# Softmax maxima and attention outputs turned by VectorE and transfers instead of TensorE transposes, keys fetched one transfer at a time

### What is the reference?

```python
x = x + _L0_attn_ref(_layernorm(x), ...)
x = x + _L0_ffn_ref(_layernorm(x), ...)      # 12 experts, 3 per token
x = x + _L1_attn_ref(_layernorm(x), ...)     # the stage of the change
x = x + _L1_ffn_ref(_layernorm(x), ...)      # 8 experts, 2 per token, and a shared one

def _L1_attn_ref(query, kv_k, kv_v, Wq, Wo):
    Q = (query @ Wq.T).reshape(B, QL, HEADS, HEAD_DIM)
    K = kv_k.reshape(KV, HEADS, HEAD_DIM); V = kv_v.reshape(KV, HEADS, HEAD_DIM)
    scores = jnp.einsum('bqhd,khd->bhqk', Q, K) * SCALE
    attn = jax.nn.softmax(scores, axis=-1)
    out = jnp.einsum('bhqk,khd->bqhd', attn, V).reshape(B, QL, HIDDEN)
    return out @ Wo.T
```

### What does the change do?

The negative maxima are split by VectorE as they stand, turned by VectorE in blocks of 32 x 32, stored to DRAM and loaded from there as rows. The outputs aren't turned any more: the sums are folded by transfers from four rows to 128 partitions, VectorE takes the reciprocals, transfers spread them over the rows of each head by way of DRAM, GpSimd multiplies, and transfers pack the products into `aT`, which lies in `acc`, in the form in which the output projection reads them. Only the last batch still turns its outputs on TensorE, there and back. The keys of the next group are fetched with each transfer waiting for the one before. The max units of a batch end four key tiles before the next batch and not three, six of them run ahead of the first batch and not five, and a front has five units instead of seven; the first front begins four tiles before the last batch.

```diff
+            bc = sb("bc", [P, S], F32, l1)
+            sums = sb("sums", [P, HG * S // P], F32, l1)
+            recs = nc.dram_tensor("reciprocals", [HG, S], F32).ap()
...
+            mparts = sb("mparts", [P, 2, QP, NP * TB], F32R, l1)
+            mrows = sb("mrows", [P, QP * HG * TB], F32, l1)
+            maxima = nc.dram_tensor("maxima", [2, QP, NP * S], F32).ap()
...
+            def load_keys_in_turn(sp, i, g, done, before):
+
+                n = before
+                for r in range(2):
+                    for s in range(SIDE):
+                        sp.wait_ge(done, 16 * n)
+                        src = kparts[K_PART[s]].rearrange("(q a r) c -> a r q c", a=2, r=DH)[r, :, g * NP:(g + 1) * NP, :]
+                        sp.dma_start(f32(kst[i][r * HALF + s * DH:r * HALF + (s + 1) * DH]), src).then_inc(done, 16)
+                        n += 1
+                sp.wait_ge(done, 16 * n)
...
-            def load_maxima(sp, i):
+            def store_maxima(sp, B):
+                sp.wait_ge(rows_ready, B + 1)
+                sp.dma_start(maxima.rearrange("r s (n q j) -> q (r s n) j", q=4, j=32), mrows[:]).then_inc(rows_out, 16)
+
+            def load_maxima(sp, B):
+                sp.wait_ge(rows_out, 16 * (B + 1))
                 for r in range(2):
-                    for s in range(QP):
-                        row = r * HALF + SIDE * DH + s
-                        sp.dma_start(f32(qst[i][row:row + 1]).rearrange("o h s -> o (h s)"),
-                                     f32(mrow[r * NP * TB:(r + 1) * NP * TB, s, :])).then_inc(rows_in, 16)
+                    row = r * HALF + SIDE * DH
+                    sp.dma_start(f32(qst[B % NB][row:row + QP]).rearrange("s h c -> s (h c)"), maxima[r]).then_inc(rows_in, 16)
...
+            def max_high(dve, B):
+                dve.wait_ge(max_done, B + 1)
+                nc.vector.tensor_copy(mparts[:, :, 0], mneg[:].rearrange("p (r n) -> p r n", r=2)).then_inc(high_done, 1)
+
+            def max_low(dve, B):
+                dve.wait_ge(high_done, B + 1)
+                nc.vector.tensor_tensor(mparts[:, :, 1], mneg[:].rearrange("p (r n) -> p r n", r=2), f32(mparts[:, :, 0]), ALU.subtract
+                                        ).then_inc(low_done, 1)
+
+            def max_turned(dve, B):
+                dve.wait_ge(low_done, B + 1)
+                if B:
+                    dve.wait_ge(rows_out, 16 * B)
+                nc.vector.transpose(mrows[:], f32(mparts[:]).rearrange("p r s n -> p (r s n)")).then_inc(rows_ready, 1)
...
-            FRONTS = [[0, 1, 3, 4, 7, 8, 10], [5, 6, 9, 11, 14, 15, 17], [13, 16, 18, 19, 22, 23, 26]]
-            AHEAD = 3
+            aT = acc[:].rearrange("p t d -> p (t d)").rearrange("p (b k s) -> p b k s", b=NB, k=KD)
+
+
+            FRONTS = [[-4, -3, -1, 0, 1], [2, 3, 6, 7, 9], [11, 12, 15, 16, 18]]
+            AHEAD = 4
...
-                    plan[(B + 1) * NKT - AHEAD].append(("turn_max", B + 1, 0))
-                    plan[(B + 1) * NKT + 2].append(("turn_out", B, 0))
...
-            EARLY = 5
+            EARLY = 6
             plan = schedule()
-            first = [("turn_max", 0, 0)] + [("max", 1, u) for u in range(EARLY)]
-            tail = ("turn_out", BATCHES - 1, 0)
-            flat = first + [e for ev in plan for e in ev] + [tail]
-
-
-            by_act = [e[0] in ("turn_max", "turn_out") and e is not tail for e in flat]
-            nth_taken = [by_act[:n + 1].count(by_act[n]) for n in range(len(flat))]
-
-            stage_in, score_mm, exp_done, value_mm, sums_taken, unit_mm, unit_taken, unit_act, mrow_act, outs_ready, out_done, late_in = \
-                l1_sems("stage_in score_mm exp_done value_mm sums_taken unit_mm unit_taken unit_act mrow_act outs_ready "
-                                  "out_done late_in")
+            first = [("max", 1, u) for u in range(EARLY)]
+            tail = [("turn_out", BATCHES - 1, 0), ("turn_back", BATCHES - 1, 0)]
...
+            def fold_sums(sp, B):
+
+                sp.wait_ge(sums_taken, B + 1)
+                for j in range(HG):
+                    sp.dma_start(sums[32 * j:32 * (j + 1), :], osb[32 * j + DH:32 * j + DH + 1, :].rearrange("o (n c) -> o n c", n=32)
+                                 ).then_inc(sums_in, 16)
+
+            def spread_recs(sp, B):
+
+                sp.wait_ge(rec_done, B + 1)
+                sp.dma_start(recs.rearrange("j (n c) -> (j n) c", n=32), sums[:]).then_inc(recs_out, 16)
+                sp.wait_ge(recs_out, 16 * (B + 1))
+                for j in range(HG):
+                    sp.dma_start(bc[32 * j:32 * j + DH, :], recs[j:j + 1, :].to_broadcast([DH, S])).then_inc(spread_in, 16)
+
+            def pack(sp, B):
+
+                g, i = divmod(B, NB)
+                sp.wait_ge(out_done, B + 1)
+                for j in range(HG):
+                    row = (g % 2) * HG * DH + j * DH
+                    sp.dma_start(aT[row:row + DH, i, g // 2, :], osb[32 * j:32 * j + DH, :]).then_inc(packed, 16)
...
+                        if B == BATCHES - 1:
+                            store_rows(sp, 0, NB)
+                        if B:
+                            fold_sums(sp, B - 1)
...
-                                load_keys(sp, (g + 1) % 2, g + 1, stage_in)
+                                load_keys_in_turn(sp, (g + 1) % 2, g + 1, stage_in, 2 + 2 * SIDE * g)
...
+                            spread_recs(sp, B - 1)
+                            pack(sp, B - 1)
                         if B + 1 < BATCHES:
-                            sp.wait_ge(rows_ready, B + 2)
-                            load_maxima(sp, (B + 1) % NB)
-                            sp.wait_ge(rows_in, 16 * 2 * QP * (B + 2))
+                            store_maxima(sp, B + 1)
+                            load_maxima(sp, B + 1)
+                            sp.wait_ge(rows_in, 16 * 2 * (B + 2))
...
-                        pool.wait_ge(outs_ready, B + 1)
-                        g, i = divmod(B, NB)
-                        nc.gpsimd.tensor_tensor(out_rows(g, i), turned.rearrange("p (t h c) -> p t h c", t=TB, h=HG)[:, :, :, 0:DH],
-                                                orec[:].unsqueeze(3).to_broadcast([P, TB, HG, DH]), ALU.mult).then_inc(out_done, 1)
-                    for b in range(NB - 1):
-                        norm_pool(pool, NB + b, main)
+                        if B == BATCHES - 2:
+                            norm_pool(pool, NB, main)
+                            norm_pool(pool, NB + 1, main)
+                        pool.wait_ge(spread_in, 16 * HG * (B + 1))
+                        nc.gpsimd.tensor_tensor(osb[:], osb[:], bc[:], ALU.mult).then_inc(out_done, 1)
...
                             if n == 0:
-                                pe.wait_ge(out_done, BATCHES - NB + b + 1)
-                            for t in range(TB):
-                                mm = nc.tensor.transpose(ps[:, bank, t * P:(t + 1) * P], acc[:, TB * b + t, n * P:(n + 1) * P], ident[:])
+                                pe.wait_ge(packed, 16 * HG * (BATCHES - NB + b + 1))
+                            for t in range(2 * n, 2 * n + 2):
+                                for k in range(KD):
+                                    mm = nc.tensor.matmul(ps[:, bank, (t % 2) * D:(t % 2 + 1) * D], aT[:, b, k, t * P:(t + 1) * P],
+                                                          wot[:, k, :], start=(k == 0), stop=(k == KD - 1))
...
-                        elif kind == "turn_max":
-                            pe.wait_ge(max_done, i + 1)
-                            mm = nc.tensor.transpose(ps[0:HG * TB, base, 0:P], mneg[:], ident[:])
-                        else:
+                        elif kind == "turn_out":
                             pe.wait_ge(sums_taken, i + 1)
                             for t in range(TB):
                                 mm = nc.tensor.transpose(ps[:, base, t * P:(t + 1) * P], osb[:, t * P:(t + 1) * P], ident[:])
+                        else:
+                            for t in range(TB):
+                                mm = nc.tensor.transpose(ps[:, base, t * P:(t + 1) * P], bc[:, t * P:(t + 1) * P], ident[:])
...
-                    take_units(first)
...
+                            if B > 1:
+                                act.wait_ge(packed, 16 * HG * (B - 1))
...
+                                max_high(dve, i)
+                                max_low(dve, i)
+                                max_turned(dve, i)
...
+                            rows = slice((NG - 1) % 2 * HG * DH, (NG - 1) % 2 * HG * DH + HG * DH)
+                            nc.vector.tensor_copy(aT[rows, NB - 1, (NG - 1) // 2, :], ps[rows, base, :]).then_inc(unit_taken, 1)
...
-                    def rest_of_maxima(B):
-
-                        dve.wait_ge(unit_act, nth_taken[flat.index(("turn_max", B, 0))])
-                        dve.wait_ge(mrow_act, B + 1)
```

(126 more changed lines are left out.)

40 lines of the change are left out of this document (18 added, 22 removed).

### What does the profiler show before the change?

One profiled execution on the slowest core, in us unless ns is written; L12 is line 12 of the kernel. 1 busy time (PEld: TensorE's weight loads), 2 busy tenths in 40 slices (PEclk: granted clock), 3 DMA queues, 4 the chain that ended last, 5 costly groups with the idle time before them and its releaser, 6 DMA issues. The chain is left out here.

```text
span 2189.4 us, 40251 instructions
## 1 busy us (share of the span) xinstructions
PE 1993.1 (91%) x16004; PEld 1007.3 (46%) x16004; DVE 1561.9 (71%) x1931; ACT 1356.3 (62%) x2694; POOL 261.6 (12%) x279
## 2 busy tenths in 40 slices
PE   6793999996478999999999999999999999998995
PEld 3553889995123333333333333333333333456773
DVE  3436212223588999999999999999999999522554
ACT  1220444441014888888888888888888888874321
POOL 0000434430310000000000000000000000001373
PEclk9895999996666999999999999999999999999998
DMA  4201667774555100006101006000002000001135
GB/s 143 78 14 60 206 219 256 258 222 143 104 71 67 12 10 14 13 2 71 14 1 14 14 1 72 14 1 14 14 1 82 1 1 2 11 21 37 36 102 167
DMA packets 151931, 141.47 MB, mean 65 GB/s; under 512 B 76698, under 2 KB 124294, under 8 KB 150982
## 3 DMA queue, kind: packets, MB, share of 16 engines
q1 hardware_dynamic: 142342, 113.24, 22.0%
q0 software_dynamic: 9408, 25.70, 3.6%
HBM read 106.40 MB, written 31.72 MB: 63 GB/s over the span
## 5 line engine op out<-in xcount | busy, mean ns | idle before, releaser
L1031 DVE TENSOR_REDUCE maxp<-banks 128x2 f32<-128x1024 f32 x1024 | 1241.3, 1224 | 53.1 <-PE banks L1025 52.2
L1489 ACT ACTIVATE pring<-banks 128x512 f32<-128x512 f32 x2048 | 1108.1, 597 | 180.9 <-PE banks L1356 67.9
L1370 PE MATMUL banks<-pring,vcur 128*17 128x256 f32 x8192 | 638.8, 387 | 6.9 <-ACT osb L1483 4.0
L1356 PE MATMUL banks<-qst,kst 50*128 50x512 f32 x2048 | 509.0, 496 | 2.7 <-DMA qst<-mrow 1.4
L1025 PE MATMUL banks<-kst,qst 50*128 50x512 f32 x2048 | 433.3, 421 | 27.0 <-DVE maxp L1031 24.0
L1356 PEld LDWEIGHTS banks<-qst,kst 50*128 50x128 f32 x2048 | 192.1, 184 | 427.6 <-ACT pring L1489 410.2
L1370 PEld LDWEIGHTS banks<-pring,vcur 128*17 128x17 f32 x8192 | 139.9, 95 | 362.9 <-issue 187.5
L1025 PEld LDWEIGHTS banks<-kst,qst 50*128 50x128 f32 x2048 | 199.5, 192 | 74.2 <-DVE maxp L1031 67.0
L773 ACT ACTIVATE hT<-banks,b 128x128 f32<-128x128 f32 x295 | 108.4, 368 | 187.7 <-PE banks L704 172.6
L911 DVE TENSOR_SCALAR yo<-banks,wblock 128x256 f32<-128x256 f32 x59 | 28.5, 483 | 224.4 <-PE banks L713 224.4
L1336 POOL TENSOR_TENSOR acc<-xn,orec 128x256 f32<-128x256 f32 x15 | 9.3, 621 | 1241.4 <-DVE orec L1534 1241.4
(11 more groups left out here) (299 smaller groups left out, 1333.4 us busy)
## 6 DMA issues: line engine op xcount, KB each, us to landing
w1r<-in_L_ffn_w SPq DMA_DIRECT2D x59, 640.0 KB, 4.9
kst<-key_parts SPq DMA_DIRECT2D x18, 512.0 KB
key_parts<-ksp SPq DMA_DIRECT2D x32, 256.0 KB, 3.2
w2all<-in_L_ffn_w SPq DMA_DIRECT2D x12, 640.0 KB, 7.7
w2all<-expert_rows SPq DMA_DIRECT2D x12, 512.0 KB, 8.7
qst<-query_parts SPq DMA_DIRECT2D x96, 64.0 KB
normed_rows<-xn SPq DMA_DIRECT2D x8, 512.0 KB, 2.9
kf<-in_kT SPq DMA_DIRECT2D x16, 256.0 KB, 5.5
```

The source lines that it names most:

```text
L1031: return nc.vector.tensor_reduce(maxp[:, B % 2, :, hp, qt, kb], ps[:, base:base + 2, :], X, ALU.max)
L1356: nc.tensor.matmul(ps[:, score_bank(n), :], kst[g % 2][rows, j // 2, kt * P:(kt + 1) * P], qst[i][rows, j // 2, :], start=True, stop=True) ...
L1370: mm = nc.tensor.matmul(ps[32 * j:32 * j + VC, 7, cols], vcur[g % 2][:, kt, j, :], pring[:, (G % 2) * HG + j, cols], start=(kt == 0 and ha ...
L1489: nc.scalar.activation(pring[:, n % (2 * HG), :], ps[:, score_bank(n), :], ACT.Exp, scale=float(DH) ** -0.5).then_inc(exp_done, 1)
```

### How fast was the old version?

| | |
|---|---|
| time, median of 3 | 2195.13 us (2191.51 to 2199.21) |
| the profiled execution | 2191.11 us, span 2189.4 us |
| granted TensorE clock, mean | 0.939 |
| TensorE busy | 1993.1 us (91%) |
| VectorE busy | 1561.9 us (71%) |
| ScalarE busy | 1356.3 us (62%) |
| GpSimd busy | 261.6 us (12%) |
| VectorE, maxima over the keys (1024) | 1241.3 us |
| ScalarE, exponentials (2048) | 1108.1 us |

### What was expected?

VectorE's maxima and TensorE's products were taken to run in lock step, broken by the turnings; -18 (steady batches), -3 (keys), -5 and -1 (last batch), -1 (last stage), +1 (first maxima) sum to -27 us: 2168 us, between 2153 and 2186.

### Did it help?

Faster: a run takes 1.5% less time than it did.

The changed kernel takes 2163.92 us (2159.26 to 2166.42, four runs) against 2196.34 us (2191.51 to 2199.21): a ratio of 0.9852, interval 0.9827 to 0.9877, 32.4 us less. They are 5 us closer than the medians, because the profiled execution of the kernel before was the fastest of its four and that of the changed kernel lay in the middle.

What follows compares the result with a forecast made beforehand.

Steps and rivals of the forecast that it cites:

- VectorE's waits: Fourteen steady attention batches: of 2.1 us waited per batch, 1.7 us freed, 0.4 us given back; 14 x 1.3 = -18 us.
- the three new VectorE operations: Short operations following each other after the maximum in each steady batch: 0.4 us given back, estimated from the present 0.28 us subtraction.
- Keys one at a time: Key-fetching batches: fetching in turn gives back perhaps 1 us in each of three, -3 us.
- The last two batches: Last batch: six transpose units of 0.66 us and one output turning less, -5 us; first front earlier, -1 us.
- The earlier start of the first front: Last batch: its first front starts earlier, -1 us.
- The start of attention: First maxima take two transfers in turn instead of one, one more early unit (1.2 us) covering it: +1 us.
- the last stage: Last stage loses one unit and one copy ahead of the routing: -1 us.
- The way to a slower kernel: SyncE's one queue brings maxima rows late; fifteen batches each 3 us late give 2213 us; chance of slower 0.07.

### Why was the prediction right?

The forecast was 2168 us, and 2163.92 us were measured. The forecast difference of 27 us meets the 27.1 us of the two profiled spans; that it does so to 0.1 us is luck, since the batches, the keys and the last two batches won 4.8 us more than forecast, and the ends (1.8 us longer instead of unchanged) and 2.9 us in work that the change leaves alone took that back.

**The main cause.** Of 27.1 us between the two profiled spans, 18.8 us came from thirteen plain attention batches, each 1.45 us shorter (80.13 to 78.68 us). The cause is work taken off TensorE, and off ScalarE next to it: each turning was a third unit of work in a key tile that has room for two. TensorE's rounds show it (a round is its work for two score tiles, 1.22 us where nothing is in the way): those around the turning of the outputs took 0.95 us more than plain ones, those around the turning of the maxima 0.72 us, together 1.67 us a batch. Added to the changed kernel, four transposes of TensorE cost 0.785 us a batch, a ScalarE copy of 0.59 us cost 0.45 us, and a VectorE maximum of 0.69 us cost nothing (78.68 to 78.72 us in nearly all batches). The turning of the outputs put back whole, with its four transposes and its copy, cost 0.96 us of the 1.45 us. The turning of the maxima and its two ScalarE copies, less three short VectorE operations, is what is left, 0.49 us; no run puts it back alone, but the trace gives 0.72 us for it before and 0.25 us at the same place after, 0.47 us.

**The size was right, the place was not.** The prediction took VectorE's waits (2.1 us a batch for score tiles and for ScalarE's copy), called 1.7 us of them freed, gave 0.4 us back for the three new VectorE operations, and came to 1.3 us a batch. The rows gave a fair size because TensorE and VectorE run in step: when TensorE turns something, VectorE waits about as long as TensorE is late. TensorE's own rounds give 1.67 us freed and 0.25 us given back, net 1.42 us. But VectorE's wait is the trace of the loss and not its place; taking 1.7 of the 2.1 us was a guess, and it was a lucky one. VectorE's 78.7 busy microseconds of 80.5 looked like a limit; its maxima take 1.22 us each there, and 1.16 us on average over nine units when it has something to catch up. So 0.69 us more in the middle of a batch cost nothing. The new VectorE work (0.17, 0.18 and 0.21 us) still costs up to 0.25 us, because it comes straight behind the operation of 0.28 us that makes the maxima: the chain holds VectorE for 0.87 us, and TensorE then waits 0.29 us for a bank that VectorE hasn't emptied. That the chain is the cause is read from the trace; it was not shortened in a run. The Trainium skill says in "VectorE: DVE Perf Modes", section "The three transpose paths", that VectorE transposes blocks of 32 x 32 only; the trace agrees with that use (one instruction on 128x32 elements, 0.21 us), and the transfers behind it put the blocks in order.

**Keys one at a time: -3 us predicted, -4.7 us measured.** Before, the batch ahead of the second fetch and those of the second and third took 0.64, 1.23 and 2.81 us more than a plain one; now none does. The 0.64 us are no matter of the keys: TensorE waited 0.57 us for the rows of the maxima. The other 4.0 us are the burst: with the six key transfers issued at once in the changed kernel, the two batches grew by 1.8 and 5.4 us. Of these, 4.5 us lie in rounds in which TensorE stood for 1.43 and 1.81 us with "issue" as the only reason (before the change for 0.64, 1.32 and 1.34 us), and 2.7 us in the three rounds behind the longest stop, which took 2.1 us instead of 1.22 us at a granted clock of 0.50. Whether the burst brought this fall of the clock about is open, since such falls are also seen with TensorE busy throughout. The Trainium skill, "Runtime: NRT & Kernel Launch", section "Instruction fetch mechanics", says that each sequencer fetches its instructions in blocks of 16 KiB by a DMA queue of its own, mostly hidden. The profile agrees on the blocks (127 transfers of the instruction queue for 2.08 MB, 16 KB each). In the 5 us ahead of the end of each of these five stops, and of a sixth of 0.76 us in the first fetch, one such transfer is seen among the key transfers, where a batch has about six of them. That TensorE waited for just this block is likely, but was not shown.

**The last two batches: -6 us predicted, -8.3 us measured**, 166.9 to 158.7 us. Part of this is no gain: the granted clock of the last batch was 0.94 before and 0.98 after. The clock stood at 0.50 for 10.2 us of that batch before and for 3.4 us after. With the changed plan the batch takes 74.5 us with no time at 0.50, 75.8 us with 3.4 us of it, 77.0 us with 6.8 us and 78.2 us with 10.2 us. At these 1.2 us for each 3.4 us, an estimate from these four runs, 2.4 us of the 8.3 us are the clock and 5.9 us the change, near the 6 us predicted. The earlier start of the first front was taken as 1 us; with all fronts four tiles later, at a clock of 1.00 in both, the two batches took 158.34 us against 157.46 us, 0.9 us.

**The ends.** The start of attention was to cost 1 us; 0.6 us were measured, which doesn't stand out: in four runs with nothing added to this stretch it took 92.9 to 97.4 us, at a granted clock of 0.91 to 0.86. For the last stage 1 us was to be won. Turning the last outputs there and back makes the way from the last copy to the next stage 1.6 us longer (3.85 to 5.45 us), and the stage itself, with one unit less ahead of the routing, is 1.9 us shorter where the last gather takes the same 4.97 us (206.0 us before, 204.1 us with the fronts later): together about nothing. In the profiled run of the changed kernel the last gather took 7.69 us instead of 4.97 us (4.86 to 7.74 us over all profiled runs), and the work ahead of attention, which is the same, 2.9 us more; both belong to the run.

**The way to a slower kernel**, maxima that arrive late behind everything else in SyncE's queue, was told as a batch start 3 us late. The rows are issued about 5 us before the batch begins, even where six key transfers in turn fill 39 us of the queue. It was the kernel before that once waited for its rows, 0.57 us.

### What carries over to other kernels?

When several engines are all about 90% busy or more in a steady loop, busy time doesn't tell which of them sets the pace: add the same half microsecond once per repetition (here a batch) to each of them in turn and look how much of it reaches the distance of two repetitions. Here it was all of it for TensorE, three quarters for ScalarE and nothing for VectorE, though VectorE was busy for 99% of the time. Where such a loop is steady, the distances between the starts of one instruction (here TensorE's score products) show where a batch loses time without any further run: here the few distances that weren't 1.22 us added up to what each batch had lost. A transpose on the pace-making engine is worth replacing by a longer way through transfers as long as the result is needed several microseconds later, and bulk transfers that have a whole batch to arrive are better issued one after another.

### What did the runs show of the hardware that was not expected?

VectorE's maxima over 128x1024 from PSUM follow each other at 1.22 us in step with TensorE, and at 1.16 us in the stretch in which VectorE catches up; with 0.69 us more work in the batch its busy time stayed at 78.2 us. So part of the recorded busy time is not needed; a chain of 0.87 us without maxima, however, held TensorE up by 0.25 us. Six transfers of 512 KB issued at once lengthened two batches by 1.8 and 5.4 us (2.7 us of the latter at half the clock), and the same six in turn cost nothing. The granted clock in the last batch, where the maxima units are absent and TensorE is busy for 74.8 of 75.8 us, lay between 0.93 and 1.00 in runs of the same work there, and the batch between 78.2 and 74.5 us with it. The clock fell to 1.2 GHz (0.50) for 3 to 7 us at a time, with TensorE busy in the microseconds before, during and after, and came back to 2.4 GHz in the same way.
